# The last expert of a mixture: shares on the up input, down sums in two banks

### What is the reference?

```python
logits = xf @ router_w.T
scores = softmax(logits, axis=-1)
topk_scores, topk_ids = top_k(scores, 2)
topk_scores = topk_scores / topk_scores.sum(-1, keepdims=True)
cw = (one_hot(topk_ids, 8) * topk_scores[..., None]).sum(1)

def body(acc, inputs):
    wg, wu, wd, w = inputs
    h = silu(xf @ wg) * (xf @ wu)
    return acc + w[:, None] * (h @ wd), None

out, _ = lax.scan(body, zeros_like(xf), (w_gate, w_up, w_down, cw.T))
...
x = x + gb * out
```

### Which lines change?

For the last expert the input of the up product is multiplied by the expert's shares, as a first part and a rest of its own (SHARED_FT), made at chunks 16 to 18. Its scaling no longer has the shares in it. Its down products are made in halves of 256 columns, each half into a bank of its own. In all down products the order is first by first, rest of the weight, rest of HS; the wait for the rest of HS stands before the third. Scaling and the addition to ACC become one operation per half.

```diff
@@ -96,6 +96,7 @@
 HALVES_LAG = 1
 DOWN_LAG = 3
 CAST_AT = range(13, 16)
+SCALED_AT = 16
 WARM = 1
 
 
@@ -237,6 +238,7 @@
             WG = sb1("WG", [P, 2, 3, FF])
             FTO = sb1("FTO", [P, GW])
             FTPART = [sb1(f"FTPART{part}", [P, GW], F32R) for part in range(2)]
+            SHARED_FT = [sb1(f"SHARED_FT{part}", [P, GW], F32R) for part in range(2)]
             early = ExitStack()
             with early:
                 sba = tensors(early)
@@ -506,6 +508,7 @@
         EXPERT_INPUT_BANK = BANK[1]
 
         SHARE_BANK = BANK[5]
+        LAST_BANKS = (BANK[6], BANK[5])
 
         def out_bank(m):
             return BANK[7 - m % 2]
@@ -926,6 +929,9 @@
                     i = act.activation(WPART[0][:, 0, k, :], WG[:, RING % 2, k, :], ACT.Copy)
                     if n == CAST_AT[-1]:
                         i.then_inc(s_whi, 1)
+                if n == SCALED_AT + 1:
+                    act.wait_ge(s_ft32, OWN + 1)
+                    act.activation(SHARED_FT[0][:, :], FTO[:, :], ACT.Copy).then_inc(s_ft, 1)
 
         @block.vector
         def _(dve):
@@ -1418,6 +1424,18 @@
                     dve.wait_ge(s_xotc, 1)
                 dve.tensor_tensor(ACC, SHARED_OUT, ACC if m else XOT[:, :], ALU.add).then_inc(s_acc, 1)
 
+            def scaled_input():
+
+                dve.wait_ge(s_rl, 1)
+                dve.wait_ge(s_ftlo, OWN)
+                dve.wait_ge(s_cwb[(E1 - 1) % 2], 16 * ((E1 - 1) // 2 + 1))
+                dve.tensor_tensor(FTO[:, :], FTO[:, :], CWB[:, E1 - 1, :], ALU.mult).then_inc(s_ft32, 1)
+
+            def scaled_rest():
+
+                dve.wait_ge(s_ft, GROUPS + OWN + 1)
+                dve.tensor_tensor(SHARED_FT[1][:, :], FTO[:, :], SHARED_FT[0][:, :], ALU.subtract).then_inc(s_ft32, 1)
+
             best_experts()
             for n in range(CHUNKS + HALVES_LAG):
                 if n < CHUNKS:
@@ -1434,17 +1452,16 @@
                     best_shares()
                 elif n == 2:
                     shares_turned()
-            dve.wait_ge(s_dn, CHUNKS)
-            dve.wait_ge(s_cwb[(E1 - 1) % 2], 16 * ((E1 - 1) // 2 + 1))
+                elif n == SCALED_AT:
+                    scaled_input()
+                elif n == SCALED_AT + 2:
+                    scaled_rest()
             dve.wait_ge(s_acc, E1 - 1)
             for h in range(HALVES):
                 cols = slice(GW // 2 * h, GW // 2 * (h + 1))
-                dve.scalar_tensor_tensor(out=SHARED_OUT[:, cols], in0=out_bank(E1 - 1)[:, cols], scalar=MODC[:, 2:3],
-                                         in1=CWB[:, E1 - 1, cols], op0=ALU.mult, op1=ALU.mult).then_inc(s_wt, 1)
-            for h in range(HALVES):
-                cols = slice(GW // 2 * h, GW // 2 * (h + 1))
-                dve.wait_ge(s_wt, E1 + h)
-                dve.tensor_tensor(FTO[:, cols], SHARED_OUT[:, cols], ACC[:, cols], ALU.add).then_inc(s_done, 1)
+                dve.wait_ge(s_dn, CHUNKS + h)
+                dve.scalar_tensor_tensor(out=FTO[:, cols], in0=LAST_BANKS[h][:, cols], scalar=MODC[:, 2:3], in1=ACC[:, cols],
+                                         op0=ALU.mult, op1=ALU.add).then_inc(s_done, 1)
 
         @block.tensor
         def _(pe):
@@ -1896,23 +1913,39 @@
                 for k, (s_gu, bank) in enumerate(((s_g, gate_bank(n)), (s_u, up_bank(n)))):
                     if k and n >= 3:
                         pe.wait_ge(s_hs, n - 2)
+                    if k and n == CHUNKS - FC:
+                        pe.wait_ge(s_ft32, OWN + 2)
                     for step, (w, f) in enumerate(((0, 0), (1, 0), (0, 1))):
                         if n == 0 and f == 1:
                             pe.wait_ge(s_ftlo, OWN)
-                        i = pe.matmul(bank, WPART[w][:, m % RING, k, P * c:P * (c + 1)], FTPART[f][:, :],
+                        of = SHARED_FT if k and m == E1 - 1 else FTPART
+                        i = pe.matmul(bank, WPART[w][:, m % RING, k, P * c:P * (c + 1)], of[f][:, :],
                                       start=(step == 0), stop=(step == 2))
                     i.then_inc(s_gu, 1)
 
             def down(n):
 
                 m, c = divmod(n, FC)
-                pe.wait_ge(s_hlo, n + 1)
                 if m >= 2 and c == 0:
                     pe.wait_ge(s_wt, m - 1)
-                for step, (w, f) in enumerate(((0, 0), (0, 1), (1, 0))):
-                    i = pe.matmul(out_bank(m), WPART[w][:, m % RING, 2, P * c:P * (c + 1)], HPART[f][:, n % HALVED, :],
-                                  start=(c + step == 0), stop=(c == FC - 1 and step == 2))
-                i.then_inc(s_dn, 1)
+                pe.wait_ge(s_hhi, n + 1)
+                if m < E1 - 1:
+                    for step, (w, f) in enumerate(((0, 0), (1, 0), (0, 1))):
+                        if step == 2:
+                            pe.wait_ge(s_hlo, n + 1)
+                        i = pe.matmul(out_bank(m), WPART[w][:, m % RING, 2, P * c:P * (c + 1)], HPART[f][:, n % HALVED, :],
+                                      start=(c + step == 0), stop=(c == FC - 1 and step == 2))
+                    i.then_inc(s_dn, 1)
+                    return
+                for half in range(HALVES):
+                    cols = slice(GW // 2 * half, GW // 2 * (half + 1))
+                    for step, (w, f) in enumerate(((0, 0), (1, 0), (0, 1))):
+                        if step == 2:
+                            pe.wait_ge(s_hlo, n + 1)
+                        i = pe.matmul(LAST_BANKS[half][:, cols], WPART[w][:, m % RING, 2, P * c:P * (c + 1)],
+                                      HPART[f][:, n % HALVED, cols], start=(c + step == 0), stop=(c == FC - 1 and step == 2))
+                    if half or n == CHUNKS - 1:
+                        i.then_inc(s_dn, 1)
 
 
             def turn_shares():
```

### What does the profiler show before the change?

One profiled execution on the slowest core, in us unless ns is written; L12 is line 12 of the kernel. 1 busy time (PEld: TensorE's weight loads), 2 busy tenths in 40 slices (PEclk: granted clock), 3 DMA queues, 4 the chain that ended last, 5 costly groups with the idle time before them and its releaser, 6 DMA issues.

```text
span 297.6 us, 5012 instructions; the slowest of 8 cores (292.5 to 297.6 us)
## 1 busy us (share of the span) xinstructions
PE 241.3 (81%) x1742; PEld 160.7 (54%) x1742; DVE 204.2 (69%) x638; ACT 153.5 (52%) x286; POOL 90.5 (30%) x105
## 2 busy tenths in 40 slices
PE   1467999999995979816667887797789999999994
PEld 0235755654441446815556743233347788888882
DVE  3887987497453620188793867869665777798776
ACT  4255357335544222004658778788632555855552
POOL 6257245643411250033330008656830000140000
PEclk9999999999997799955555579989995999999999
DMA  5999920007019950072000002545400251000001
GB/s 118 315 319 326 337 90 2 0 2 262 21 35 312 293 211 2 16 134 85 1 0 1 2 0 81 133 116 164 147 1 0 75 148 63 4 0 0 2 0 35
DMA packets 9432, 28.67 MB, mean 96 GB/s; under 512 B 1144, under 2 KB 3768, under 8 KB 8384
## 3 DMA queue, kind: packets, MB, share of 16 engines
q1 hardware_dynamic: 9408, 28.36, 31.5%
HBM read 28.08 MB, written 0.28 MB: 95 GB/s over the span
## 4 chain that ended last, share of the span: by engine, by line
PE 54%; DVE 21%; POOL 7%; ACT 6%; DMA 6%; issue 3%; SPq 1%; DVEq 0%; POOLq 0%; ACTq 0%
PE pair L1902 15%; PE pair L1913 7%; PE pair L1576 5%; PE pair L1587 5%; DVE STATS L955 4%; DMA WG<-in_wd 4%; POOL RSTD L579 3%; POOL WPART L668 3%; PE pair L1731 2%; PE pair L1715 2%; DVE MV L964 2%; DMA X<-in_x 2%; DVE PROB L1300 2%; PE pair L1678 2%; ACT KQS L832 2%
## 5 line engine op out<-in xcount | busy, mean ns | idle before, releaser
L668 POOL TENSOR_TENSOR WPART<-WG,WPART 128x512 fp32r<-128x512 f32 x24 | 31.1, 1323 | 68.4 <-ACT WPART L926 35.5
L1902 PE MATMUL pair<-FTPART,WPART 128*128 128x512 f32 x192 | 51.4, 407 | 0.4 <-DVE RL L1354 0.4
L579 POOL TENSOR_TENSOR RSTD<-VAR,HALF 128x4 f32<-128x4 f32 x25 | 26.4, 1055 | 66.1 <-DVE VAR L969 65.8
L1902 PEld LDWEIGHTS pair<-FTPART,WPART 128*128 128x128 f32 x192 | 37.9, 198 | 8.6 <-issue 0.4
L890 ACT ACTIVATE PROB<-pair 128x1024 f32<-128x1024 f32 x34 | 32.1, 1034 | 6.4 <-PE pair L1833 4.9
L914 ACT ACTIVATE PROB<-pair 128x512 f32<-128x512 f32 x32 | 19.1, 598 | 29.0 <-PE pair L1902 29.0
L1403 DVE TENSOR_TENSOR PROB<-pair,PROB 128x512 f32<-128x512 f32 x32 | 22.1, 690 | 14.7 <-ACT PROB L914 9.8
L1913 PE MATMUL pair<-HPART,WPART 128*128 128x512 f32 x96 | 26.9, 392 | 0.1
L1300 DVE TENSOR_TENSOR PROB<-PROB,MASK 128x128 f32<-128x128 f32 (+1 forms) x34 | 21.9, 668 | 6.3 <-ACT PROB L890 6.2
L1833 PE MATMUL pair<-PROB,VQ 128*32 128x512 f32 (+15 forms) x256 | 19.4, 417 | 7.2 <-DVE PROB L1300 6.9
L1397 DVE TENSOR_TENSOR HPART<-PROB,HPART 128x512 fp32r<-128x512 f32 x32 | 22.7, 710 | 0.1
(11 more groups left out here) (250 smaller groups left out, 460.2 us busy)
## 6 DMA issues: line engine op xcount, KB each, us to landing
W<-in_w SPq DMA_DIRECT2D x4, 2048.0 KB, 23.1
LATE<-in_w SPq DMA_DIRECT2D x4, 2048.0 KB, 12.1
WG<-in_wg SPq DMA_DIRECT2D x8, 256.0 KB, 3.6
WG<-in_wu SPq DMA_DIRECT2D x8, 256.0 KB, 3.9
WG<-in_wd SPq DMA_DIRECT2D x8, 256.0 KB, 5.6
VQ<-shares SPq DMA_DIRECT2D x8, 256.0 KB, 3.2
X<-in_x SPq DMA_DIRECT2D x4, 256.0 KB, 9.1
SECOND<-in_second SPq DMA_DIRECT2D x1, 656.0 KB, 11.3
```

Source lines behind the costliest of these rows:

```text
L579: rstd = pool.tensor_tensor(RSTD[:, g, :], VAR[:, g, :], HALF[:, :], ALU.pow)
L668: i = pool.tensor_tensor(WPART[1][:, m % RING, k, :], WG[:, m % 2, k, :], WPART[0][:, m % RING, k, :], ALU.subtract)
L1902: i = pe.matmul(bank, WPART[w][:, m % RING, k, P * c:P * (c + 1)], FTPART[f][:, :], start=(step == 0), stop=(step == 2))
```

### How fast was the old version?

| | before |
|---|---|
| median of 3 runs | 298.17 us (298.09 to 298.38) |
| the profiled execution's own time | 299.33 us |
| its span on the slowest core (4) | 297.6 us |
| spans of the 8 cores | 292.5 to 297.6 us |
| busy in the span: PE, DVE, ACT, POOL | 81%, 69%, 52%, 30% |
| granted TensorE clock, 234 to 297.6 us | 1.00 of full speed, 2.4 GHz |

### What was predicted before the run?

TensorE sets the pace to the last up product, then VectorE binds the changed tail: sum done at 293.33, two 0.44 us halves end about 294.3 instead of 295.33, gain 1.05; added work counted nothing. Forecast 297.2 us, range 296.8 to 298.0.

### Faster or slower?

The kernel needs nearly the same time, 0.49% less.

| | before | after |
|---|---|---|
| runs timed against each other, median | 297.81 us (20 runs) | 296.46 us (20 runs) |
| ratio, with its 95% interval | | 0.9951 (0.9934 to 0.9968) |
| span of the profiled execution's slowest core | 297.6 us | 295.1 us (core 4 in both) |
| first gate or up product of the last stage to first down product of the tail | 65.62 to 65.65 us on six cores, 66.5 on cores 0 and 4 | 65.62 to 65.65 us on seven cores, 66.5 on core 4 |
| tail, all eight cores | 4.96 to 4.97 us | 3.88 to 3.89 us |

By the ratio the gain is 1.46 us of 297.81, between 0.95 and 2.0.

A forecast was written before the change was run, and what follows sets the result against it.

The forecast's parts named there:

- VectorE would bind in the changed tail, and the gain would be 1.05 us: End of last stage: VectorE finishes last rest and sum at 293.33, two joined halves end about 294.3 instead of 295.33.
- Of the last chunk only the products with the rest would wait, so that five of six halves' worth no longer stood behind it: Last chunk's down products: only those with the rest wait for it; five of six halves' worth leave the series.
- The first half is read from a bank that is already complete: Joined scaling and adding at the end: the first half, 0.44 us, reads a bank already complete.
- Half-width products at 0.11 to 0.15 us each: Last expert's down products: 24 of half width from 290.5, at 0.11 to 0.15 us each, end between 293.2 and 294.1.
- The way to a slower kernel: Last down products: if weight loads make halves cost 0.227, last half ends 296.4, kernel 299.3 us; slower at 0.08.
- At the upper bound of 0.15 us: Last down products at the slowest expected half-width cost: the last half ends near 294.7, the gain shrinks to 0.6 us.
- The extra operations twelve chunks earlier cost nothing, because VectorE has gaps of 0.75 us there: Twelve chunks earlier: one multiply, copy and subtraction, about 0.7 us each, fit VectorE's gaps; TensorE sets the pace; nothing counted.
- the level that the gain was taken from: Whole kernel: the time before the change, from which the 1.05 us gain at the tail leads to the forecast 297.2 us.
- The rival: Ahead of the tail: added operations or the different place of tensors win 0.4 us; no chance given.
- 0.66 us: Tail with joined operation but down products as before: expected 4.31 us, this much less than before.

### Why was the prediction right about the tail and wrong in its level and range?

**The main cause.** The kernel became faster because its tail, the time from the first of the last expert's down products to the end of the last VectorE operation, fell from 4.97 to 3.88 us on every core. Two things did it, and each was run alone. (HS are the hidden values, which are split into a first part and a rest; the rest is made last.) One is that scaling and addition were joined into one VectorE operation, which they could be because the shares already sat in the up input (tail 4.38 us, 0.59 gained). The other is that of each chunk's three down products only the third needs the rest of HS, so that VectorE no longer waits for TensorE (with the two banks, tail 4.60, 0.36 gained). Together they give 1.09, which is 0.14 more than the two apart; 0.11 of that is the pause ahead of the first half, which is 0.11 and 0.08 us with one of the two alone and 0.04 before and after.

**VectorE would bind in the changed tail, and the gain would be 1.05 us.** Right: 1.09 was measured. The last rest, the sum over the experts before and the two joined halves follow each other in the trace with no gap over 0.04 us, and each takes what its like took before.

**Of the last chunk only the products with the rest would wait, so that five of six halves' worth no longer stood behind it.** The direction is right, the count is not: in the kernel's order two of chunk 31's six half products stand ahead of the wait and four behind it. It cost nothing, since TensorE, with 24 half products in a row, shows no wait for a rest in the tail, where it waited 0.53 and 0.27 us before.

**The first half is read from a bank that is already complete.** True, but the halves and the second bank gain hardly anything: with all down products in one bank and in whole width the tail is 3.91 us. The products were done 0.05 us before VectorE was free. What counted in the edit to the products was the order, which in whole width moves two of each chunk's three ahead of its rest: with one bank, whole width and the joined operation, the old order took 4.38 us and the new one 3.91. Half products do need the second bank, it seems, though it was not run: their last ends 0.16 us after the first joined half begins (292.12 and 291.96).

**Half-width products at 0.11 to 0.15 us each.** Right: 24 weight loads took 3.18 us after, the last one 0.19 of it, which leaves (3.18 - 0.19) / 23 = 0.130 us each. The way to a slower kernel, 0.227 us for a half as for a whole product, did not happen. (At the upper bound of 0.15 us the prediction let the gain shrink to 0.6 us. By its own terms it is 0.8: products to 294.1 and one half of 0.44 end at 294.5, where the tail before ends at 295.33.) Still, two halves cost 0.26 us where a whole one costs 0.227. The Trainium skill, page "TensorE: Matmul & The Clock Gate", section "Back-to-back issue gap", says that the spacing in a stream of weight loads and matmuls is set by both; the trace agrees in so far as halving the columns did not halve the spacing. The 131 ns or so that the same section of the Trainium skill gives for 512 columns were not seen: the measurement here, with fp32r operands, is 227 ns, and it decides.

**The extra operations twelve chunks earlier cost nothing, because VectorE has gaps of 0.75 us there.** The cost was right for the changed kernel, the reason was not. The gap was read at 288.60 us, near the end of the stage; at chunks 16 to 18 VectorE's rows before show none, from 260.65 to 268 us. Two operations there take 1.60 and 1.77 us in place of 0.68, before and after alike, while GpSimd's three operations run (4.38 us, from 259.01 before and 257.61 after). VectorE's timeline of the kernel after, at these chunks, shows the new operations (L1432 and L1437) in a queue without gaps:

```profile
259.25 1.60 DVE L1403 TENSOR_TENSOR HPART<-PROB,HPART 128x512 fp32r<-128x512 f32 x1
260.77 1.77 DVE L1425 TENSOR_TENSOR SCRATCH<-SCRATCH 128x512 f32<-128x512 f32 x1
262.47 0.68 DVE L1432 TENSOR_TENSOR FTO<-FTO,VQ 128x512 f32<-128x512 f32 x1
263.07 0.68 DVE L1409 TENSOR_TENSOR PROB<-pair,PROB 128x512 f32<-128x512 f32 x1
...
266.27 0.68 DVE L1437 TENSOR_TENSOR SHARED_FT<-FTO,SHARED_FT 128x512 fp32r<-128x512 f32 x1
```

Whether this reaches TensorE depends on the order of the down products. With the new operations added to the kernel before, and read by nothing, the weight loads of the down products waited once, 0.2 us, for a rest of HS on every core, and the stage took about 0.06 us longer; the time was 1.0009 times that of before (0.9981 to 1.0037). The same wait stands in the kernel with the joined operation and the old order. With the new order there is no such wait, and the stage takes 65.62 to 65.65 us on the cores on which the clock rose early, as before. So the order of the products paid for the added work as well.

**The step that failed is the level that the gain was taken from, and with it the range: 297.2 us, from 296.8 to 298.0.** The level was the median of three runs of before, 298.17 us; less the gain of 1.05 that is 297.1, and the lower end lies only 0.4 us below the forecast. Over 20 runs the kernel before stood at 297.81, and at 297.61 without the one of 313.96. Less the 1.09 us of the tail that is 296.72 or 296.52, outside the range either way; 296.46 was measured. So the level was 0.36 to 0.56 us too high, and the range left no room for it, though single runs of before lie between 297.05 and 299.34 (19 of the 20). The forecast change of about 1.0 us lies in the interval of the measured one, 0.95 to 2.0.

**What stays open** is whether anything was won beside the tail. The ratio makes the gain 1.46 us (0.95 to 2.0), the medians without the run of 313.96 us 1.15, the tail 1.09; they do not differ clearly. The rival was that the added operations, or the other place of the tensors in memory, win 0.4 us ahead of the tail. The mean span of the eight cores speaks against it: with the added operations alone it was 0.16 us longer than before (0.21 shorter to 0.53 longer), and with the whole change but one bank 1.09 shorter (0.84 to 1.33), where the tail was 1.06 shorter. For the whole change itself there is no such mean of before from the same runs. The 2.5 us between the spans of the two profiled executions are the tail's 1.09 and an earlier start of the last stage on the slowest core, 222.47 us against 223.84. The change edits nothing ahead of that start, and over the cores of all six profiled executions it lies anywhere between 218.0 and 223.8 us, so chance is the likelier reading.

### What carries over to other kernels?

At the end of a kernel, list what each engine still has to do behind the last event that all wait for, and the waits between the engines: the chain that ends last is the time. Work moved off it is gained if it lands where another engine sets the pace; here 0.59 of 0.66 us was. Order the terms of a sum so that the input that arrives last is needed by the last product only; do this before splitting banks, since here the order left 0.02 us for halves and a second bank to win. Look for idle time at the place where the added work will run: here the gap was read some twelve chunks away from it. And give a forecast from few runs a range that also holds the spread of the level: here three runs and twenty differed by 0.36 us, nearly the lower margin of the range.

### What did the runs show of the hardware that was not expected?

Halving a product's columns from 512 to 256 brought its spacing from 0.227 to 0.130 us, not to half: twelve products of 512 columns took 2.92 us in the tail, and 24 of 256 columns 3.16. And while three GpSimd operations ran (4.38 us), two VectorE operations of 128 x 512 between tiles took 1.60 and 1.77 us in place of 0.68, before and after; one that reads a bank took its usual 0.69 in that time.
